# Attention: the shares of both heads turned by VectorE's blocks and DMAs, with second PSUM banks and ScalarE copies

## The chip, the cores and the metric

The kernel runs on one core of a Trainium2 chip. The metric is the device time of one execution in microseconds, lower is better. TensorE is called PE here, VectorE DVE, ScalarE ACT, GpSimd POOL and SyncE SP. SP issues nearly all DMAs.

## What is computed

Two layers on 16 sequences of 512 tokens, 128 wide. Layer 0 is a Mamba block (state-space scan over 16 states) and 8 experts. Layer 1 is attention and then 48 experts that each choose their tokens. The change is mostly in layer 1's attention:

```python
x = x + mamba(layernorm(x));  x = x + experts8(layernorm(x))
x = x + attention(layernorm(x))
#   xn = rms_norm(x) * (gamma + 1)
#   q, k, v = xn @ w_qkv               16 heads of 64; q * 64 ** -0.5
#   attn = softmax(q @ k.T)            512 x 512 per head and sequence
#   out = (attn @ v, heads side by side) @ w_out
x = x + experts48_expert_choice(layernorm(x))
```

## The kernel before, in words

The program has three stages, one after the other: `mamba_and_experts` (to about 1185 us of the profiled execution), `attention` (to about 3045 us), and `chosen_experts`. Each engine runs its own list of instructions in order, with semaphores between them.

**Attention.** All is float32. The unit of work is g, 0 to 31 in a sequence ("batch" below): a pair of heads (g // 4) for one tile of 128 queries (g % 4). There are 16 batches, so 128 pairs and 512 units. PE's list goes in steps of two units (g even):
- `score(g+2)`, `score(g+3)`: both heads' 128x512 scores into one of two PSUM buffers `s_ps`. Each waits until the exponentials of the unit two before it have been taken (`exped`).
- `turn(g)`: PE transposes the first head's 128x512 shares into `pt_ps` (four transposes). They wait for the scaled shares (`evened_first` from POOL, or `evened_act` from ACT).
- `misc`: one of the projections q, k, v of a later pair, each into the one bank `m_ps`, in turn; the out-projection of the batch before at g = 10, its row turn at 14, its logits at 18, the next batch's `norm_turn` at 26.
- `weigh(g-8)`, `weigh(g-7)`: shares times v, both heads, 32 matmuls; LAG = 8 units.
- `turn(g+1)` and another projection.

DVE does `maxes` (the rows' maxima straight from `s_ps`), `invert` (one over the sums), `block_turn` (for the second head only: a 128x512 transpose in 32x32 blocks), the copies of q, k and v out of PSUM, the residual, the norms and the logits' keys. ACT does `exps` (two exponentials of 128x512 a unit, with their sums), `turn_half` (copies the turned first head out of PSUM), `even` (scales the first head's shares of odd units) and `o_copy`. POOL's `even` scales the second head's shares of all units and the first head's of even ones. SP's `move(n)` puts the blocks of pair n in their places: 16 DMAs of 32 partitions x 2 KB, after all four `block_turn`s of the pair and after the `weigh`s of pair n-2, whose buffer it reuses. `weigh` of a pair's first unit waits for `moved`.

**The head of the kernel.** SP issues 21 loads on one semaphore, and every engine waits for all of them. Then batch 0 of the Mamba stage goes through its preparation (norm, projections, convolution, softplus) with nothing to overlap it; POOL does the norm, the series, delta and du.

Of the kernel before, what the change touches and what calls it, by code (L numbers as in the profile page):

```python
# [7 lines left out]
F32 = mybir.dt.float32  # L8
# [63 lines left out]
def mamba_and_experts(nc, c, cst, x_all, decay_home, hc_home, NB):  # L72
# [7 lines left out]
    with ExitStack() as ctx:  # L80
# [6 lines left out]
        def sem(name):  # L87
# [29 lines left out]

        stats = sb("stats", [P, TPB, 6], F32)
# [59 lines left out]
        loaded = sem("loaded")  # L178
        x_loaded = sem("x_loaded")
# [23 lines left out]
        soft_done = sem("soft_done")  # L203
        ser_done = sem("ser_done")
# [34 lines left out]
        NLOAD = 20  # L239
        loads = [(w_in[:, :, :], cst["w_in"]), (w_out[:, :, :], cst["w_out"]), (w_xp[:, :, :], cst["w_xp"]),  # L240
                 (w_dt[:, :, :], cst["w_dt"]), (conv_w[:, :, :], cst["conv_w"]), (conv_b[:, :], cst["conv_b"]),
                 (dt_b[:, :], cst["dt_b"]), (skip[:, :], cst["skip"]), (a_log[:, :, :], cst["a_log"]),
                 (pick_b[:, :, :], cst["pick_b"]), (pick_e[:, :, :], cst["pick_e"]),
                 (ident_b[:, :], cst["ident_b"]), (ident_f[:, :], cst["ident_f"]), (w_gate[:, :], cst["w_gate"]),
                 (b_gate[:, :], cst["b_gate"].partition_broadcast(P)), (w1[:, :, :], cst["w1"]),
                 (b1[:, :], cst["b1"]), (w2[:, :, :], cst["w2"]), (b2[:, :], cst["b2"]),
                 (rank8[:, :], cst["rank8"])]
        assert len(loads) == NLOAD
# [16 lines left out]
        def _(sp):  # L265
            sp.dma_start(x_all[:, 0:TPB, :], x_dram[:, 0:TPB, :]).then_inc(loaded, 16)
            for dst, src in loads:
                sp.dma_start(dst, src).then_inc(loaded, 16)
# [26 lines left out]
        def _(pool):  # L295
# [5 lines left out]
            pool.wait_ge(prepared, 6)  # L301
# [12 lines left out]
            def half_series(s):  # L314

                pool.wait_ge(soft_done, 5 * s + 4)
                pool.tensor_tensor(ser[:, :, :], ser[:, :, :], ex[:, :, :], ALU.mult).then_inc(ser_done, 1)

            def deltas(s, par):
                pool.wait_ge(lp_done, s + 1)  # L320
                pool.wait_ge(soft_done, 5 * s + 2)
# [64 lines left out]

            normalise(0)
            half_series(0)
            deltas(0, 0)
            dus(0, 0)  # L390
# [13 lines left out]
        def _(act):  # L404
            act.wait_ge(loaded, 16 * (NLOAD + 1))
            act.activation(a_exp[:, :, :], a_log[:, :, :], ACT.Exp).then_inc(prepared, 1)
            act.wait_ge(prepared, 6)
# [52 lines left out]
            def soft_exp(s):  # L460
# [3 lines left out]
                act.activation(dt_raw[:, :, :], dt_v[:, :, :], ACT.Relu).then_inc(soft_done, 1)  # L464
                act.wait_ge(soft_done, 5 * s + 1)
                act.activation(ex[:, :, :], ex[:, :, :], ACT.Exp, scale=-1.0).then_inc(soft_done, 1)

            def soft_half(s):
                act.wait_ge(soft_done, 5 * s + 3)
                wait(act, lp_done, s)  # L470
                act.activation(ser[:, :, :], ex[:, :, :], ACT.Copy, scale=-0.5, bias=1.0).then_inc(soft_done, 1)

            def soft_ln(s):
                act.wait_ge(soft_done, 5 * s + 3)
# [45 lines left out]
            def sequence(i, par, prep, post, tail):  # L520
                for n in range(NST):
# [26 lines left out]
                    if prep:  # L548
# [4 lines left out]
                        if n == 9:  # L553
                            soft_exp(i + 1)
                            soft_half(i + 1)
                    if post:
                        mix_copy(i - 1) if n == 3 else None
                        choice_copies(i - 1) if n == 7 else None

            norm_flip(0)  # L560
# [6 lines left out]
            proj_copy(0, 0)  # L567
            dt_copy(0)
# [3 lines left out]
            soft_ln(0)  # L572
            for n in range(3):
                decays(0, n, 0)
# [15 lines left out]
        def _(dve):  # L590
            dve.wait_ge(loaded, 16 * (NLOAD + 1))
            dve.wait_ge(prepared, 6)
            dve.tensor_scalar(a_neg[:, :, :], a_exp[:, :, :], -1.0, None, ALU.mult).then_inc(v_const, 1)
            dve.tensor_copy(scal[:, 0:8], conv_w[:, :, :].rearrange("p a b -> p (a b)")).then_inc(v_const, 1)
            dve.tensor_copy(scal[:, 8:10], conv_b[:, :]).then_inc(v_const, 1)
            dve.tensor_copy(scal[:, 10:12], dt_b[:, :]).then_inc(v_const, 1)
            dve.tensor_copy(scal[:, 12:14], skip[:, :]).then_inc(v_const, 1)
            dve.wait_ge(v_const, 5)
            for k in range(2 * TAPS):
                dve.tensor_scalar(conv_d[:, k, :], ident_b[:, :], scal[:, k:k + 1], None, ALU.mult).then_inc(v_const, 1)  # L600
            dve.wait_ge(v_const, 5 + 2 * TAPS)
# [19 lines left out]
            def log_part(s):  # L621
                dve.wait_ge(ser_done, s + 1)
                dve.wait_ge(soft_done, 5 * s + 5)
# [84 lines left out]

            sums(0)
            silu(0)  # L710
            log_part(0)
            sequence(0, 0, True, False, False)
# [13 lines left out]
        def _(pe):  # L726
            pe.wait_ge(loaded, 16 * (NLOAD + 1))
            pe.wait_ge(prepared, 6)
            pe.wait_ge(v_const, 5 + 2 * TAPS)
# [140 lines left out]
            norm_turn(0)  # L870
            x_half(0)
            convolve(0)
            z_half(0)
            project(0)
            dt_project(0, 0)
            pick(0, 0, 0)
# [18 lines left out]
def attention(nc, c, w, loaded, x_all, keys, logits_all, run_max, NB):  # L895
# [4 lines left out]
    with ExitStack() as ctx:  # L900
# [11 lines left out]
        T_RING = LAG + 2  # L912
# [40 lines left out]
        pt_ps = pb("pt_ps", [P, 2, TPB, P])  # L953
        o_ps = pb("o_ps", [P, SEQ])
# [9 lines left out]
        sq_step = sem("sq_step")  # L964
        sq_made = sem("sq_made")
        len_made = sem("len_made")
        len_step = sem("len_step")
# [17 lines left out]
        turned = sem("turned")  # L985
# [1170 lines left out]
```

## Time and profile before

| | us |
|---|---|
| median of 3 runs (lowest, highest) | 3572.11 (3563.35, 3572.82) |
| the profiled execution | 3567.54 |
| its span | 3565.7 |
| PE busy | 3057.8 (86%) |
| DVE busy | 2648.7 (74%) |
| POOL busy | 2364.4 (66%) |
| ACT busy | 2320.6 (65%) |

Busy time is a mean over three stages with different limits. What a change to attention is worth must be read from that stage's own stretches: which engine is busy all the time there, and what it does between one unit and the next. Pitch, in what follows, is the time from the start of one instruction to the start of the next on its engine when nothing waits; it is a little under the duration that a row shows, since instructions overlap at their ends.

### The profile page before, as it was taken

Reading aid. Unit: us, or ns where it says so; the run is one execution under the profiler, and the core shown is the slowest. Engines: PE = TensorE matmul, PEld = TensorE weight load, DVE = VectorE, ACT = ScalarE, POOL = GpSimd, SP = SyncE. Lnnn points to the kernel's source line nnn. Section 1 sums busy time; section 2 is a strip of 40 time slices with the busy share of each in tenths; the row PEclk is TensorE's granted clock in tenths of the full one; section 3 lists DMA queues with packets and bytes.
Section 4 is the critical chain, followed back from the end, with each engine's and each line's share of the span. In section 5 each row is a group of like instructions: output and inputs, shape, how many; then the busy total and the mean of one; then the engine's idle time right before and its main releaser. Section 6 shows DMA issues by size and latency. Waiting matters only on the chain. (4 is left out here: it accounts for less than half of the span.)

```text
span 3565.7 us, 65520 instructions
## 1 busy us (share of the span) xinstructions
PE 3057.8 (86%) x23361; PEld 2072.5 (58%) x23361; DVE 2648.7 (74%) x4195; ACT 2320.6 (65%) x4485; POOL 2364.4 (66%) x1534
## 2 busy tenths in 40 slices
PE   3788888888887799999999999999999998547775
PEld 1344444444443577777777777777777776435543
DVE  4999999999997477777777777777777775786541
ACT  5788888888884476666666676666666675015543
POOL 3778778777775376667766676666766675007776
PEclk9999999999999899999999999999999999888887
DMA  3100100100100133333333333333333333104443
GB/s 123 41 30 24 37 34 24 36 30 30 36 31 7 43 83 79 80 80 81 79 81 80 78 82 80 81 80 75 85 80 79 79 83 78 39 6 80 89 93 67
DMA packets 173749, 222.90 MB, mean 63 GB/s; under 512 B 50336, under 2 KB 88992, under 8 KB 173344
## 3 DMA queue, kind: packets, MB, share of 16 engines
q1 hardware_dynamic: 155040, 204.28, 21.7%
q0 software_dynamic: 18432, 14.95, 2.9%
q8 instruction: 170, 2.79, 0.4%
q14 instruction: 107, 0.88, 0.1%
HBM read 68.34 MB, written 16.52 MB: 24 GB/s over the span
## 5 line engine op out<-in xcount | busy, mean ns | idle before, releaser
L1073 POOL TENSOR_SCALAR b_probs<-b_probs,b_inv 128x512 f32<-128x512 f32 x512 | 801.9, 1566 | 578.7 <-DVE b_inv L1245 578.7
L1113 ACT ACTIVATE b_probs<-b_s_ps,b_neg_max 128x512 f32<-128x512 f32 x1024 | 695.3, 694 | 456.2 <-DVE b_neg_max L1240 456.2
L341 POOL TENSOR_TENSOR choice_place<-a_h,a_c_row 128x1024 f32<-128x1024 f32 x256 | 545.6, 2134 | 233.7 <-DVE a_h L688 228.5
L1240 DVE TENSOR_REDUCE b_neg_max<-b_s_ps 128x2 f32<-128x1024 f32 x512 | 601.6, 1216 | 46.5 <-PE b_s_ps L1406 46.5
L688 DVE TENSOR_TENSOR_SCAN a_h<-key_home,a_drive 128x1024 f32<-128x1024 f32 x256 | 584.5, 2283 | 25.3
L783 PE MATMUL a_y_ps<-choice_place,a_ident_f 128*128 128x512 f32 x1024 | 509.6, 621 | 107.8 <-POOL choice_place L341 95.7
L1406 PE MATMUL b_s_ps<-b_k_t,b_q_t 64*128 64x256 f32 x4096 | 514.3, 390 | 2.7 <-ACT b_probs L1113 2.7
L1429 PEld LDWEIGHTS b_o_ps<-b_probs_t,b_v 128*64 128x64 f32 x4096 | 444.3, 138 | 121.3 <-issue 104.4
L1429 PE MATMUL b_o_ps<-b_probs_t,b_v 128*64 128x128 f32 x4096 | 505.8, 277 | 7.3 <-DMA b_moved_t<-b_blocks 6.0
L1429 PE MATMUL b_o_ps<-b_moved_t,b_v 128*64 128x128 f32 x4096 | 505.8, 277 | 0.0
L1406 PEld LDWEIGHTS b_s_ps<-b_k_t,b_q_t 64*128 64x128 f32 x4096 | 375.8, 187 | 151.2 <-ACT b_probs L1113 65.7
L1429 PEld LDWEIGHTS b_o_ps<-b_moved_t,b_v 128*64 128x64 f32 x4096 | 444.3, 138 | 0.0
L1126 ACT ACTIVATE b_probs_t<-b_pt_ps 128x512 f32<-128x512 f32 x512 | 306.3, 598 | 151.3 <-PE b_pt_ps L1415 151.3
L1076 POOL TENSOR_SCALAR b_probs<-b_probs,b_inv 128x512 f32<-128x512 f32 x256 | 400.4, 1564 | 0.0
L1415 PE MATMUL b_pt_ps<-attention_ident,b_probs 128*128 128x128 f32 x2048 | 335.1, 286 | 42.3 <-POOL b_probs L1076 38.7
L1252 DVE STREAM_TRANSPOSE b_blocks<-b_probs 128x512 f32<-128x512 f32 x512 | 356.0, 696 | 2.3 <-POOL b_probs L1073 2.3
L783 PEld LDWEIGHTS a_y_ps<-choice_place,a_ident_f 128*128 128x128 f32 x1024 | 183.3, 192 | 299.9 <-POOL choice_place L341 148.0
L681 DVE TENSOR_TENSOR a_drive<-a_du,a_b_ps 128x1024 f32<-128x1024 f32 x256 | 314.2, 1227 | 45.7 <-PE a_b_ps L776 18.4
L1415 PEld LDWEIGHTS b_pt_ps<-attention_ident,b_probs 128*128 128x128 f32 x2048 | 214.6, 141 | 179.6 <-POOL b_probs L1076 93.8
L1245 DVE RECIPROCAL b_inv<-b_sums 128x2 f32<-128x2 f32 x512 | 80.2, 159 | 240.1 <-ACT b_probs L1113 240.1
L482 ACT ACTIVATE key_home<-a_delta,a_a_neg 128x512 f32<-128x512 bf16 x256 | 183.2, 716 | 70.0 <-DVE a_h L688 62.4
L1113 ACT ACTIVATION_READ_ACCUMULATOR b_probs<-b_s_ps,b_neg_max 128x1 f32 x1024 | 215.4, 210 | 0.0
(230 smaller groups left out, 5144.2 us busy)
## 6 DMA issues: line engine op xcount, KB each, us to landing
b_moved_t<-b_blocks SPq DMA_DIRECT2D x2048, 64.0 KB, 2.0
a_c_row<-a_c_rows SPq DMA_DIRECT2D x64, 512.0 KB, 3.6
c_w<-in_e_w SPq DMA_DIRECT2D x48, 256.0 KB, 2.6
out<-x_all SPq DMA_DIRECT2D x16, 256.0 KB, 2.6
token_rows<-b_xl SPq DMA_DIRECT2D x16, 256.0 KB, 3.1
c_w<-in_e_w SPq DMA_DIRECT2D x48, 64.0 KB, 2.6
token_rows<-x_all SPq DMA_DIRECT2D x1, 1536.0 KB, 12.5
c_xg<-token_rows,c_slot_token POOLq DMA_INDIRECT x96, 2.7
```

The source lines that it names most:

```text
L341: pool.tensor_tensor(hc[:, n % 2, :, :], h[:, n % 4, :, :], c_row[:, n, :].unsqueeze(1).to_broadcast([P, 2, SEQ]), ALU.mult).then_inc(hc_m ...
L681: dve.tensor_tensor(drive[:, :, :], du[:, par, :, :], b_ps[:, :].unsqueeze(1).to_broadcast([P, 2, SEQ]), ALU.mult).then_inc(drove, 1)
L688: dve.tensor_tensor_scan(h[:, n % 4, :, :].rearrange("p a b -> p (a b)"), decay[:, n % 4, :, :].rearrange("p a b -> p (a b)"), drive[:, :, ...
L783: ins = pe.matmul(y_ps[:, k, :], ident_f[:, :], hc[:, n % 2, k, :], start=n == 0, stop=n == NST - 1)
L1073: pool.tensor_scalar(probs[:, g % 4, 1, :], probs[:, g % 4, 1, :], inv[:, g % 4, 1:2], None, ALU.mult).then_inc(evened_second, 1)
L1076: pool.tensor_scalar(probs[:, g % 4, 0, :], probs[:, g % 4, 0, :], inv[:, g % 4, 0:1], None, ALU.mult).then_inc(evened_first, 1)
L1113: ins = act.activation(probs[:, g % 4, h, :], s_ps[:, g % 2, h, :], ACT.Exp, bias=neg_max[:, g % 2, h:h + 1], accum_out=sums[:, g % 2, h:h ...
L1240: dve.tensor_reduce(neg_max[:, g % 2, :], s_ps[:, g % 2, :, :], AX.X, ALU.max, negate=True).then_inc(maxed, 1)
L1252: dve.transpose(blocks[:, n % 2, :, g % 4, :, :].rearrange("p k t q -> p t k q"), probs[:, g % 4, 1, :].rearrange("p (t k c) -> p t k c", ...
L1406: ins = pe.matmul(s_ps[:, g % 2, h, cols], q_t[own_rows, j % 2, t * P:(t + 1) * P], k_t[own_rows, j % 2, cols], start=half == 0, stop=half ...
L1415: ins = pe.transpose(pt_ps[:, g % 2, kt, :], probs[:, g % 4, 0, kt * P:(kt + 1) * P], ident[:, :])
L1429: ins = pe.matmul(o_ps[h * DH:(h + 1) * DH, t * P:(t + 1) * P], v[:, j % V_RING, kt, h * DH:(h + 1) * DH], shares, start=kt == 0, stop=kt ...
```

## The change

What it does in attention:
- `turn`, `turn_half`, `pt_ps` and `probs_t` go. `block_turn` on DVE turns both heads (two block transposes a unit); `blocks` and `moved_t` hold both heads, and `move` still issues 16 DMAs a pair, now 32 partitions x 4 KB each. `weigh` reads both heads from `moved_t` and waits for `moved` alone.
- The first head's shares of units g % 4 = 1 alone are scaled by ACT (one a pair, before two); POOL scales the others (seven of eight, before six).
- The PSUM banks set free give `o_ps` a second bank and q and v a bank of their own (`qv_ps`); k keeps `m_ps`.
- The q, k, v copies move from DVE to ACT. `invert(g+2)` follows each `block_turn(g)`. The batch's extra work sits at g = 12, 16, 20, 24 of PE's list.

At the head of the kernel: loads are issued in another order on four semaphores (the first tokens, six small ones, three early weights, the rest), batch 0's norm, series, delta and du move from POOL to DVE, two dummy activations load ACT's tables early. In the Mamba loop ACT's Relu moves behind Exp and the half series.

```diff
@@ mamba_and_experts
-        loads = [(w_in[:, :, :], cst["w_in"]), ...
+        small_loads = [ident_b, conv_w, conv_b, dt_b, skip, a_log]
+        early_loads = [w_in, w_xp, w_dt]
+        late_loads = [pick_b, ident_f, w_out, w_gate, b_gate, rank8, b2, pick_e, w1, b1, w2]
...
                 act.activation(ex[:, :, :], dt_v[:, :, :], ACT.Abs).then_inc(soft_done, 1)
-                act.activation(dt_raw[:, :, :], dt_v[:, :, :], ACT.Relu).then_inc(soft_done, 1)
...
+            def soft_relu(s):
+                act.activation(dt_raw[:, :, :], dt_v[:, :, :], ACT.Relu).then_inc(relu_done, 1)
...
+            dve.wait_ge(x_first, 16)
             sums(0)
+            constants_made()
+            first_norm()
             silu(0)
+            first_series()
             log_part(0)
+            first_delta()
@@ attention
-        probs_t = sb("probs_t", [P, T_RING, TPB, P])
-        blocks = sb("blocks", [P, 2, TPB, TPB, TPB, BLOCK])
-        moved_t = sb("moved_t", [P, 2, TPB, TPB, TPB, BLOCK])
+        blocks = sb("blocks", [P, 2, TPB, 2, TPB, TPB, BLOCK])
+        moved_t = sb("moved_t", [P, 2, TPB, 2, TPB, TPB, BLOCK])
...
-        pt_ps = pb("pt_ps", [P, 2, TPB, P])
-        o_ps = pb("o_ps", [P, SEQ])
+        o_ps = pb("o_ps", [P, 2, SEQ])
+        qv_ps = pb("qv_ps", [P, SEQ])
         m_ps = pb("m_ps", [P, SEQ])
...
-        AT_PROJECT, AT_ROW_FLIP, AT_LOGITS, AT_FLIP = 10, 14, 18, 26
+        AT_PROJECT, AT_ROW_FLIP, AT_LOGITS, AT_FLIP = 12, 16, 20, 24
...
@@ SP, move(n)
-                        sp.dma_start(moved_t[k * BLOCK:(k + 1) * BLOCK, n % 2, a, :, :, :],
-                                     blocks[a * BLOCK:(a + 1) * BLOCK, n % 2, k, :, :, :]).then_inc(moved[n % 2], 16)
+                        sp.dma_start(moved_t[k * BLOCK:(k + 1) * BLOCK, n % 2, a, :, :, :, :],
+                                     blocks[a * BLOCK:(a + 1) * BLOCK, n % 2, k, :, :, :, :]).then_inc(moved[n % 2], 16)
@@ POOL, even(i, g)
-                if g % 2 == 0:
+                if g % 4 != 1:
                     pool.tensor_scalar(probs[:, g % 4, 0, :], probs[:, g % 4, 0, :], inv[:, g % 4, 0:1], None,
@@ ACT
-            def turn_half(i, g, first):
...
+            def q_copy(n, j): ...
+            def k_copy(n, j): ...
+            def v_copy(n, j): ...
             def sequence(i, first, more):
+                for g in range(0, NU, 2):
+                    if g % 4 == 0:
                         even(i, g + 1)
+                    if more or g + 2 < NU:
+                        for ahead in (g + 2, g + 3):
+                            exps(i, ahead, 0)
+                            exps(i, ahead, 1)
+                    if g % 4 == 2:
...
+                            q_copy(i, j)
+                            k_copy(i, j)
...
+                            v_copy(i, j)
@@ DVE
             def block_turn(i, g):
...
+                for h in (1, 0):
...
+                    ins = dve.transpose(blocks[:, n % 2, :, h, g % 4, :, :].rearrange("p k t q -> p t k q"),
+                                        probs[:, g % 4, h, :].rearrange("p (t k c) -> p t k c", t=TPB, c=BLOCK))
+                ins.then_inc(blocked, 1)
...
             def sequence(i, first, more):
                 for g in range(NU):
+                    if g % 2 == 0 and (more or g + 2 < NU):
                         maxes(i, g + 2)
                         maxes(i, g + 3)
+                    block_turn(i, g)
+                    if more or g + 2 < NU:
                         invert(i, g + 2)
@@ PE
-            def turn(i, g, first):
...
             def weigh(i, g):
...
-                pe.wait_ge(turned_out, i * NU + g + 1)
                 if t == 0:
                     pe.wait_ge(moved[n % 2], MOVES * (n // 2 + 1))
                     pe.wait_ge(v_out, n + 1)
-                    pe.wait_ge(o_out, n) if n else None
+                    pe.wait_ge(o_out, n - 1) if n >= 2 else None
...
             def sequence(i, first, more):
+                for g in range(0, NU, 2):
+                    for ahead in (g + 2, g + 3):
                             score(i, ahead, first)
...
-                    turn(i, g, first)
-                    misc(i, g, first, more)
+                    for behind in (g - LAG, g - LAG + 1):
                             weigh(i, behind)
...
+                    project(i, g, first, more)
```

`project` issues q and k of a pair at g % 4 = 2, and v, then any out-projection, row turn, logits or `norm_turn`, at g % 4 = 0.

## Rows read from the trace of the kernel before

**Rows 1.** The page: busy time and share of the span, per engine.

```profile
PE 3057.8 (86%) x23361; PEld 2072.5 (58%) x23361; DVE 2648.7 (74%) x4195; ACT 2320.6 (65%) x4485; POOL 2364.4 (66%) x1534
```

**Rows 2.** Windows: stretch, length, PE, PEld, DVE, ACT, POOL; clock, DMA share, GB/s.

```profile
1527.30:1540.00 12.70, 12.70 (x127) 9.56 (x126) 9.05 (x15) 8.46 (x22) 7.83 (x6) 1.00 0.34 84
...
1565.50:1585.40 19.90, 19.82 (x190) 16.73 (x190) 10.66 (x18) 9.95 (x25) 10.47 (x8) 1.00 0.23 55
...
sum 112.60, PE 109.49 PEld 85.02 DVE 83.37 ACT 74.99 POOL 76.79; mean PE 13.69 PEld 10.63 DVE 10.42 ACT 9.37 POOL 9.60
...
2185.00:2190.00 5.00, 5.00 (x60) 4.47 (x60) 4.64 (x17) 3.56 (x9) 3.07 (x3) 1.00 0.43 105
```

**Rows 3.** PE's timeline: start, length, then the instructions merged.

```profile
1511.67 1.02 PE L1381 MATMUL b_m_ps<-b_xn_t,attention_w_q 128*128 128x512 f32 x2
1512.62 2.00 PE L1406 MATMUL b_s_ps<-b_k_t,b_q_t 64*128 64x256 f32 x16
...
1515.63 1.02 PE L1386 MATMUL b_m_ps<-b_xn_t,attention_w_k 128*128 128x512 f32 x2
...
1518.48 0.66 PE L1415 MATMUL b_pt_ps<-attention_ident,b_probs 128*128 128x128 f32 x4
1518.97 1.06 PE L1392 MATMUL b_m_ps<-attention_w_v,b_xn_t 128*128 128x128 f32 x8
1519.96 2.00 PE L1406 MATMUL b_s_ps<-b_k_t,b_q_t 64*128 64x256 f32 x16
1521.89 0.33 PE L1415 MATMUL b_pt_ps<-attention_ident,b_probs 128*128 128x128 f32 x1
...
1574.81 7.31 PE L1438 MATMUL b_m_ps<-attention_w_o,b_o_t 128*128 128x128 f32 x64
```

**Rows 4.** DVE's timeline: a plain stretch; the residual behind the out-projection.

```profile
1500.76 2.35 DVE L1240 TENSOR_REDUCE b_neg_max<-b_s_ps 128x2 f32<-128x1024 f32 x2
1503.02 0.70 DVE L1252 STREAM_TRANSPOSE b_blocks<-b_probs 128x512 f32<-128x512 f32 x1
1503.65 0.65 DVE L1231 COPY b_k_t<-b_m_ps 128x512 f32<-128x512 f32 x1
...
1582.16 0.69 DVE L1258 TENSOR_TENSOR x_all<-x_all,b_m_ps 128x512 f32<-128x512 f32 x1 [5.61 <-PE b_m_ps L1438]
```

**Rows 5.** Lines, 1250 to 3000 us: busy, mean ns, idle before and its releaser.

```profile
L1073 POOL TENSOR_SCALAR b_probs<-b_probs,b_inv 128x512 f32<-128x512 f32 x494 | 773.7, 1566 | 548.4 <-DVE b_inv L1245 548.4
...
L1245 DVE RECIPROCAL b_inv<-b_sums 128x2 f32<-128x2 f32 x494 | 77.3, 159 | 228.4 <-ACT b_probs L1113 228.3
```

**Rows 6.** ACT's timeline: two exponentials in a row.

```profile
1503.16 0.69 ACT L1113 ACTIVATE b_probs<-b_s_ps,b_neg_max 128x512 f32<-128x512 f32 x1
...
1503.83 0.70 ACT L1113 ACTIVATE b_probs<-b_s_ps,b_neg_max 128x512 f32<-128x512 f32 x1
```

**Rows 7.** SP's timeline, the moves' landing, and SP's waits from 1250 to 3000 us.

```profile
2181.41 8.14 SPq L1031 DMA_DIRECT2D b_moved_t<-b_blocks  x13
...
DMA to landing us min/median/max: 1.9/2.0/3.7
...
SPq L1028 <- PE b_o_ps L1429: 209.1, 100, 8.1
SPq L1031 <- DVE b_blocks L1252: 200.6, 108, 2.8
```

**Rows 8.** Timeline of the head of the kernel.

```profile
5.08 0.43 SPq L268 DMA_DIRECT2D a_a_log<-in_a_log  x1
...
15.72 0.18 DVE L593 TENSOR_SCALAR a_a_neg<-a_a_exp 128x32 f32<-128x32 f32 x1 [15.72 <-ACT a_a_exp L406]
...
21.72 1.04 POOL L312 TENSOR_TENSOR a_xn<-a_centred,a_rstd 128x512 bf16<-128x512 f32 x1
...
50.95 2.11 POOL L323 TENSOR_TENSOR a_delta<-a_dt_raw,a_lp 128x1024 bf16<-128x1024 bf16 x1 [1.36 <-DVE a_lp L625]
...
55.30 1.23 DVE L681 TENSOR_TENSOR a_drive<-a_du,a_b_ps 128x1024 f32<-128x1024 f32 x1 [4.42 <-POOL a_du L329]
```

More of the change, by code:

```diff
@@ L558, in sequence @@
                         choice_copies(i - 1) if n == 7 else None
+            act.activation(warm[:, :], eps_t[:, 0:1], ACT.Sigmoid)
             norm_flip(0)
@@ L567, in _ @@
             proj_copy(0, 0)
+            act.activation(warm[:, :], eps_t[:, 0:1], ACT.Exp)
             dt_copy(0)
@@ L1158, in sequence @@
                             o_copy(i - 1, NPAIR + j)
-                    if g == AT_FLIP and more:
-                        norm_flip(i + 1)
-            norm_flip(0)
+                    else:
+                        j = g // 4 + 1
+                        if j < NPAIR:
+                            v_copy(i, j)
+                        elif more:
+                            v_copy(i + 1, 0)
+                        if g == AT_ROW_FLIP and not first:
+                            row_flip(i - 1)
+                        if g == AT_FLIP and more:
+                            norm_flip(i + 1)
+            norm_flip(0)
+            q_copy(0, 0)
+            k_copy(0, 0)
+            v_copy(0, 0)
+            q_copy(0, 1)
+            k_copy(0, 1)
             for g in range(2):
@@ L1409, in score @@
                 ins.then_inc(scored, 1)
-            def turn(i, g, first):
-                pe.wait_ge(evened_act if g % 2 else evened_first, (i * NU + g) // 2 + 1)
-                pe.wait_ge(turned_out, i * NU + g - 1) if not first or g >= 2 else None
-                for kt in range(TPB):
-                    ins = pe.transpose(pt_ps[:, g % 2, kt, :], probs[:, g % 4, 0, kt * P:(kt + 1) * P], ident[:, :])
-                ins.then_inc(turned, 1)
             def weigh(i, g):
@@ L1492, in misc @@
-                if g == AT_FLIP and more:
-                    norm_turn(i + 1)
+                        project_v(i + 1, 0, n + 1)
+                    if not first and g in (AT_PROJECT, AT_ROW_FLIP, AT_LOGITS):
+                        pe.wait_ge(k_out, n + 1)
+                        out_project(i - 1) if g == AT_PROJECT else None
+                        row_turn(i - 1) if g == AT_ROW_FLIP else None
+                        logits(i - 1) if g == AT_LOGITS else None
+                    if g == AT_FLIP and more:
+                        norm_turn(i + 1, k_out, n + 1)
@@ L1495, in sequence @@
             def sequence(i, first, more):
-                for g in range(NU):
-                    for ahead in (g + 2, g + 3) if g % 2 == 0 else ():
+                for g in range(0, NU, 2):
+                    for ahead in (g + 2, g + 3):
                         if ahead < NU:
```

316 lines of the change are left out of this document (146 added, 170 removed).

## The prediction

> **What bounds the kernel now.** I read the page first: PE is the busiest engine, but 86% is a mean over three stages [rows 1]. So I cut one batch of attention into eight windows, one a pair: the first row is a plain pair, the second the one with the out-projection, then the sum of all eight. PE is busy in all of the plain pair's 12.70 us, and in 109.5 of the batch's 112.6 us; DVE has 83.4, POOL 76.8, ACT 75.0 [rows 2]. Sixteen batches of 112.6 make 1802 us, half the kernel, and PE's work is the length of it. The waits say the same: POOL and DVE idle for a value from the engine before them in the loop [rows 5], which costs nothing while PE is full. The head of the kernel is another matter: there nothing overlaps, and the first DVE instruction starts at 15.72 us, behind all 21 loads [rows 8].
>
> **What the change takes from PE.** From start to start, a turn is 1518.97 - 1518.48 = 0.49 us, two units' scores 1.93 (1521.89 - 1519.96), q 0.95, k and two units' sums 2.85 together, so 1.90 for the sums, v 0.99, the out-projection 7.3 [rows 3]. A batch has 32 turns: 16 us. PE's batch falls from 109.5 to 93.5. If PE alone set the time, 16 batches would give back 16 x (112.6 - 93.5) = 306 us. I don't believe in all of it, because the same work comes back elsewhere:
>
> - **DVE** gets 32 more block transposes a batch at a pitch of 0.63 and loses 24 copies at about 0.6 [rows 4]: 83.4 + 20.2 - 14.4 = 89.2 us.
> - **POOL** gets one more scaling a pair at 1.56 [rows 5]: 76.8 + 12.5 = 89.3 us. A pair is 7 scalings, 10.9 us.
> - **ACT** loses 32 turn copies and 8 scalings and gets 24 copies, all of about 0.6: 75 falls to about 65.
> - **SP** issues 16 moves a pair as before. Thirteen take 8.14 us, 0.63 each [rows 7]. It waited 410 us in some 124 pairs, 3.3 a pair, so 14.1 - 3.3 = 10.8 us a pair are issuing (10.1 plus a hiccup): 86 us a batch.
>
> PE 93.5, POOL 89, DVE 89, SP 86: four lists within 8%, tied in loops. So the next bound isn't one engine but the order in which they wait.
>
> **The loops of a plain pair.** PE's own work is 2 x 1.93 + 2 x 1.90 + 0.95 + 0.95 + 0.99 = 10.5. POOL's is 10.9. DVE: four maxima at 1.13, eight transposes at 0.63, four inverts at about 0.1 [rows 4, 5], 9.9. The move loop is the long one: after a pair's last block transpose, 16 issues (10.1 to 10.8) and a landing (2.0, with twice the bytes I take 2.3), some 12.4 us, then the pair's sums, and PE's list on to scores three pairs later (10.5), then maximum, exponentials (0.67 each [rows 6]), two scalings and transposes (9): 32 us for three pairs, 10.7 each. The reuse of `moved_t` gives 19 for two pairs, 9.5. All lie at 9.5 to 10.9, so a plain pair should take about 10.9 us instead of 12.7.
>
> **The batch's extra work.** It costs more than PE's share of it. DVE waits in order for the out-projection, 5.6 us today [rows 4], with its inverts queued behind, and POOL waits for those. I followed one batch with these durations, the origin at the end of the scores of unit 15 and each step starting at the latest of what its waits name. The out-projection (at g = 12) ends at 10.1. Meanwhile DVE stands at `residual`, so invert(15) comes at 12.2 instead of about 8, then the row statistics, and `maxes(16)` at 13.5. POOL starts unit 15 at 12.2, unit 16 at 17.1, unit 18 at 24.5, idle 7.4 us in all. Scores of unit 17 end at 12.0, of 19 at 18.5 (waiting for exponentials), of 21 at 25.8 (DVE's `row_norm` holds the maxima). From there PE is full to g = 24, where it waits 0.8 us for the move of pair 4; then 27 at 44.2, 31 at 57.5, the next batch's unit 3 at 68.8, 7 at 80.5, 11 at 91.2, 15 at 102.0. The moves of pairs 5, 6, 7 and of the next batch's first come 0.2 to 1.1 us late each. That is 102 us a batch, 8.5 more than PE's work: some 4 at the out-projection and the norms, the rest in POOL's pace and the moves. For handoffs I left out I add 1: **103 us**. Gain 16 x (112.6 - 103) = 154 us.
>
> **The copies** on ACT are placed one step ahead of their use and run while PE scores and DVE takes maxima; ACT idles 37.6 of the batch's 112.6 us [rows 2], waiting for maxima. I cost them at nothing; without that cover each would lengthen ACT's half of the loop by 0.6, at most 24 x 0.6 = 14 us a batch, and that would bring attention back to about today's pace. The second `o_ps` bank removes a wait that today ends early; nothing.
>
> **The head.** Loads are issued a little under 0.5 us apart (a_log's, the tenth, at 5.08 [rows 8]). The first tokens and the six small loads are issued by 4.0 and, with 2 us to land as a move has, are there at 6. DVE starts 9.7 us sooner. Its sums run before the constants, and POOL's 3.4 us of norm become 1.2 on POOL, hidden behind the constants, and 1.1 on DVE: xn, ready at 22.76 today, at about 9: 13.7 us. Behind it two table loads go off the path (1.3 and about 0.7), Relu likewise (1.0), and delta and du fall from 2.11 each on POOL [rows 8] to about 0.7 and 1.2 on DVE: 2.3. Together 19; I take **18**. Between 8 (if the first landings queue behind the later loads, or the rest of the tokens holds back the c rows) and 22. The shift should reach the end, as every later batch's start hangs on DVE's list of the batch before. Relu's move in the Mamba loop: no DVE work changes, nothing (from 5 us better to 5 worse).
>
> **The DMAs, where the trace of before doesn't show the new size.** Each move grows from 64 to 128 KB. During moves back to back (the last window) the 16 DMA engines are busy 0.43 of the time at 105 GB/s [rows 2]: twice the bytes would make it 0.86, still within the issue pitch. So I take the pitch as it is, with a landing 0.3 us later; the other end is that 105 GB/s is already all that 32 partitions give, 1.26 us a move. Pace per move decides: the change loses attention's whole gain at 14.1 / 16 = 0.88 us. The Trainium skill (Advanced Engine Details and Errata, section DMA Bandwidth Details) says that SBUF has 16 ports of 27.2 GB/s, each tied to 8 partitions. Estimated from that page, 32 partitions have four ports, 109 GB/s, and a move of 128 KB takes 1.2 us: by that rule the change is slower. The 105 GB/s of the row neither confirms nor refutes it, as the issue pitch alone would give the same.
>
> **The sum.** Profiled execution 3567.5 (span 3565.7 and 1.8 around it), near the median of 3572: 3567.5 - 154 - 18 = **3396 us**.
>
> **Rivals.**
> - *PE alone sets the pace* (the loops overlap better than by hand): 306 + 18, 3244. For it: PE is the largest of the four sums. Against: DVE's 5.6 us stand at the residual happens in any order. To half of the way, 3320.
> - *DVE, POOL and ACT form one loop that holds the old pace* (unit handed round: maximum, exponentials, invert, scaling, transposes): a batch of 108 to 112, 3475 to 3549. For it: POOL's 548 us of waiting for inverts [rows 5]. Against: that wait exists because PE is late; invert no longer waits behind two units.
> - *Moves slow down partly*, 0.75 to 0.88 us each: a pair of 12 to 14 us, a batch of 103 to 112, 3400 to 3549.
> - *Moves are bound by their 32 partitions* (the other side): 16 x 1.26 = 20.2 us a pair, 128 x 20.2 = 2586 instead of 1802: 3567.5 + 784 - 18 = 4333. It decides from 0.88 us a move. For it: 105 GB/s could be a ceiling. Against: the engines are idle for 57% of that very stretch [rows 2].
> - *The change doesn't do what it says* (PE waits as long for moves as it spent on turns): that is the third rival at its end.
>
> **Chances.** Forecast with a batch of 98 to 107 us (3316 to 3460): 0.62. PE's pace, 3240 to 3316: 0.09. Old pace by the engines' loop, to 3549: 0.09. Partly slower moves: 0.10. Bound by partitions: 0.10. The range leaves out the slower rival and the far half of the fast one: 3290 to 3500. Around 0.3% (11 us) is what a measurement of this kernel can tell from no change. Faster: 0.88; same: 0.02; slower: 0.10.
>
> **What would show it.** Right: windows of a plain pair near 10.9 us with PE busy about 97%; `block_turn` twice 512 at 0.70; POOL idle under 10% in plain pairs; SP's pitch still 0.63 with a DMA share near 0.85 during moves; the residual's wait on DVE near 5.6 us; the first drive near 37 us instead of 55.30. Wrong: sums (`weigh`) that wait for the moves in every pair, an SP pitch or a landing well above 0.63 and 2.3 us, the block transposes longer than 0.70 beside POOL's work, or PE's granted clock under 1.00 now that it has gaps.

## The result, and the profile after

| | before | after |
|---|---|---|
| median of 3 runs (lowest, highest), us | 3572.11 (3563.35, 3572.82) | 3455.52 (3452.36, 3457.92) |
| the profiled execution | 3567.54 | 3457.92 |
| its span | 3565.7 | 3456.1 |
| attention, first to last `maxes` | 1798.7 | 1711.7 |

The ratio is 0.968, 95% interval 0.9654 to 0.9706: 3.2% faster, 62 us slower than forecast (3457.9 against 3396). Of the 109.6 us between the spans, 22 were gained by the time attention takes its first maximum (1206.17 before, 1183.83 after), 87 in attention, nothing behind it. Of the 22, 19 are there at attention's first instruction on DVE (1185.14 and 1166.05) and belong to the head; 3 are gained in attention's own opening.

The page's first part, to be held against [rows 1]:

```profile
PE 2846.2 (82%) x21244; PEld 1899.0 (55%) x21313; DVE 2725.2 (79%) x4330; ACT 2187.2 (63%) x4231; POOL 2555.4 (74%) x1657
```

The turns have gone from PE and the scalings have come to POOL as expected. Now one batch of the kernel after, in windows cut at the scores of a pair's first unit, as in [rows 2] (stretch, length, PE, PEld, DVE, ACT, POOL; clock, DMA share, GB/s):

```profile
1503.60:1514.30 10.70, 10.70 (x111) 8.07 (x110) 9.43 (x17) 8.08 (x20) 10.09 (x7) 1.00 0.81 185
1514.30:1525.40 11.10, 10.68 (x109) 7.98 (x108) 9.86 (x17) 8.63 (x23) 11.06 (x8) 1.00 0.82 184
1525.40:1547.30 21.90, 17.94 (x173) 15.17 (x172) 9.76 (x16) 7.13 (x18) 10.55 (x7) 1.00 0.74 169
...
1572.40:1588.00 15.60, 11.77 (x112) 8.31 (x113) 14.97 (x33) 8.25 (x22) 13.01 (x9) 1.00 0.65 149
...
sum 107.20, PE 96.20 PEld 72.77 DVE 88.17 ACT 67.08 POOL 89.46; mean PE 12.03 PEld 9.10 DVE 11.02 ACT 8.38 POOL 11.18
```

The sums are those of the forecast: DVE 88.2 (89.2 expected), POOL 89.5 (89.3), ACT 67 (65), PE 96 (93.5; these windows fell by 13.3 us of PE's work, not by 16). The plain pairs shown (first two rows) take 10.7 and 11.1, PE busy in 10.7 of each. Over 13 batches plain pairs take 11.1 to 11.8, 11.4 in the mean (12.8 before), a little more than the 10.9 of the forecast and than PE's own work. What is far off is the third row, the pair with the out-projection: 21.9 us, of which PE works 17.9 and ACT only 7.1. Before, this pair took 19.9 with PE full [rows 2]. The last row shown, the pair with the keys and the next batch's norm, has DVE at 15.0 of 15.6.

Waits from 1250 to 2900 us (engine, line waited for; us in total, times, longest):

```profile
ACT b_probs L1154 <- DVE b_neg_max L1290: 329.6, 230, 4.0
POOL b_probs L1114 <- DVE b_inv L1295: 274.2, 101, 11.9
ACT b_o_t L1183 <- PE b_m_ps L1459: 182.4, 15, 12.8
DVE b_inv L1295 <- ACT b_probs L1154: 160.3, 15, 11.4
```

The last two are one event a batch. They are new: ACT waits 12 us for the out-projection, and DVE 11 us for ACT. The timeline of one such stretch, by engine (start, length, instruction, idle time before it and its releaser):

```profile
1428.56 7.31 PE L1459 MATMUL b_m_ps<-attention_w_o,b_o_t 128*128 128x128 f32 x64
1438.66 2.03 PE L1436 MATMUL b_s_ps<-b_k_t,b_q_t 64*128 64x256 f32 x10 [2.79 <-ACT b_probs L1154]
...
1422.72 0.60 ACT L1171 ACTIVATE b_k_t<-b_m_ps 128x512 f32<-128x512 f32 x1
1435.97 0.60 ACT L1183 ACTIVATE b_o_t<-b_o_ps 128x512 f32<-128x512 f32 x1 [12.64 <-PE b_m_ps L1459]
1436.46 0.71 ACT L1161 ACTIVATE b_probs<-b_probs,b_inv 128x512 f32<-128x512 f32 x1
1437.07 0.68 ACT L1154 ACTIVATE b_probs<-b_s_ps,b_neg_max 128x512 f32<-128x512 f32 x1
...
1426.07 1.29 DVE L1308 STREAM_TRANSPOSE b_blocks<-b_probs 128x512 f32<-128x512 f32 x2
1438.55 0.17 DVE L1295 RECIPROCAL b_inv<-b_sums 128x2 f32<-128x2 f32 x1 [11.18 <-ACT b_probs L1154]
1438.63 0.67 DVE L1314 TENSOR_TENSOR x_all<-x_all,b_m_ps 128x512 f32<-128x512 f32 x1
...
1438.91 1.57 POOL L1114 TENSOR_SCALAR b_probs<-b_probs,b_inv 128x512 f32<-128x512 f32 x1 [11.90 <-DVE b_inv L1295]
```

ACT comes to `o_copy(i, 0)` at 1423.3. That copy overwrites `o_t`, which the out-projection of the batch before still has to read, so it waits for `projected`. Behind it in ACT's list stand `even` and the exponentials of units 14 and 15, whose maxima have been there since 1426.1. Before, PE had the out-projection at g = 10 and ACT's copy came at g = 11, behind the exponentials. Now the out-projection is at g = 12 and the copy at g = 10, two units ahead of it. Everything else follows: no exponentials, no inverts on DVE, nothing for POOL, and PE, done at 1435.9, waits 2.8 us more for a free `s_ps`. The wait of DVE that I had forecast, at `residual`, has length zero here; it hides behind the longer one in front of it.

The moves and the waits around them (the page's DMA row, then waits of SP and of PE from 1250 to 2900 us), to be held against [rows 7]:

```profile
b_moved_t<-b_blocks SPq DMA_DIRECT2D x2048, 128.0 KB, 2.4
...
SPq L1072 <- DVE b_blocks L1308: 163.8, 88, 4.6
SPq L1069 <- PE b_o_ps L1450: 139.6, 16, 10.5
...
PE b_o_ps L1450 <- DMA b_moved_t<-b_blocks: 57.2, 66, 2.8
```

Twice the bytes cost 0.4 us of landing. One issue takes a median of 0.59 us as before, and a pair's 16 issues 10.8 us (10.6 before). But PE now stands for a move in 66 of some 120 pairs, 57 us in all; before, it did once in the whole kernel, for 6.0 us. The head of the kernel, against [rows 8]:

```profile
3.64 0.43 SPq L274 DMA_DIRECT2D a_a_log<-in_a_log  x1
3.75 0.87 DVE L628 BATCH_NORM_STATS2 a_stats<-x_all 128x6 f32<-128x128 f32 x4 [3.75 <-DMA x_all<-in_x]
...
7.35 1.11 DVE L733 TENSOR_SCALAR a_xn<-x_all,a_moments,a_rstd 128x128 bf16<-128x128 f32 x4
...
33.28 0.69 DVE L744 TENSOR_TENSOR a_delta<-a_dt_raw,a_lp 128x1024 bf16<-128x1024 bf16 x1
...
35.26 1.23 DVE L702 TENSOR_TENSOR a_drive<-a_du,a_b_ps 128x1024 f32<-128x1024 f32 x1
```

The first drive comes 20.0 us sooner (55.30 before).

### The profile page after: what moved, and what is told of

Same layout as the page of the kernel before. It is cut to its first block and busy times, and to the rows that moved or that the text cites. A ratio compares the mean times of both kernels' runs of the same rounds, so it can differ in the third digit from the quotient of the medians.

```text
span 3456.1 us, 60241 instructions
## 1 busy us (share of the span) xinstructions
PE 2846.2 (82%) x21244; PEld 1899.0 (55%) x21313; DVE 2725.2 (79%) x4330; ACT 2187.2 (63%) x4231; POOL 2555.4 (74%) x1657
## 5 line engine op out<-in xcount | busy, mean ns | idle before, releaser
L1114 POOL TENSOR_SCALAR b_probs<-b_probs,b_inv 128x512 f32<-128x512 f32 x512 | 801.3, 1567 | 293.7 <-DVE b_inv L1295 293.3
L1308 DVE STREAM_TRANSPOSE b_blocks<-b_probs 128x512 f32<-128x512 f32 x1024 | 667.3, 686 | 83.2 <-POOL b_probs L1117 54.6
L1436 PE MATMUL b_s_ps<-b_k_t,b_q_t 64*128 64x256 f32 x4096 | 552.1, 405 | 104.1 <-ACT b_probs L1154 98.6
L1117 POOL TENSOR_SCALAR b_probs<-b_probs,b_inv 128x512 f32<-128x512 f32 x384 | 601.9, 1568 | 0.0
L1450 PEld LDWEIGHTS b_o_ps<-b_moved_t,b_v 128*64 128x64 f32 x8192 | 461.5, 141 | 168.7 <-DMA b_moved_t<-b_blocks 110.5
L1693 POOL DMA_INDIRECT c_xg<-token_rows,c_slot_token x96 | 111.9, 1165 | 162.1 <-DVE c_slot_token L1993 133.2
L1183 ACT ACTIVATE b_o_t<-b_o_ps 128x512 f32<-128x512 f32 x128 | 77.5, 605 | 206.4 <-PE b_m_ps L1459 182.4
L1711 POOL DMA_INDIRECT out<-c_yw,c_slot_token x96 | 161.9, 1686 | 52.3 <-issue 25.6
L1295 DVE RECIPROCAL b_inv<-b_sums 128x2 f32<-128x2 f32 x512 | 62.8, 123 | 161.8 <-ACT b_probs L1154 161.8
L1744 ACT ACTIVATE c_hid<-c_h_ps,choice_b 128x256 f32<-128x256 f32 x192 | 88.2, 473 | 154.0 <-PE c_h_ps L1832 153.3
L496 ACT ACTIVATE key_home<-a_delta,a_a_neg 128x511 f32<-128x511 bf16 x256 | 180.8, 706 | 0.0
```

The source lines that it names most:

```text
L1114: pool.tensor_scalar(probs[:, g % 4, 1, :], probs[:, g % 4, 1, :], inv[:, g % 4, 1:2], None, ALU.mult).then_inc(evened_second, 1)
L1117: pool.tensor_scalar(probs[:, g % 4, 0, :], probs[:, g % 4, 0, :], inv[:, g % 4, 0:1], None, ALU.mult).then_inc(evened_first, 1)
L1308: ins = dve.transpose(blocks[:, n % 2, :, h, g % 4, :, :].rearrange("p k t q -> p t k q"), probs[:, g % 4, h, :].rearrange("p (t k c) -> p ...
L1436: ins = pe.matmul(s_ps[:, g % 2, h, cols], q_t[own_rows, j % 2, t * P:(t + 1) * P], k_t[own_rows, j % 2, cols], start=half == 0, stop=half ...
L1450: ins = pe.matmul(o_ps[h * DH:(h + 1) * DH, j % 2, t * P:(t + 1) * P], v[:, j % V_RING, kt, h * DH:(h + 1) * DH], moved_t[:, n % 2, :, h, ...
L1711: pool.indirect_dma_start(out=out, out_offset=bass.IndirectOffsetOnAxis(ap=slot_token[:, e, h:h + 1], axis=0), in_=yw[:, e % 4, h, :], in_ ...
```

## The experiments

Each ratio is to runs of the kernel before on the same chip: median 3565.56 us on the first (late copy, POOL's list, half the bytes, old head), 3566.74 on the second (both edits, copies on DVE, the changed kernel again, four moves on ACT), 3565.96 on the third (old head and changed kernel again). "A batch" is the mean over 13 batches from the end of unit 15's scores to the same point of the next batch, worked out from the score records of each trace. The first chip did not run the changed kernel. Its medians elsewhere are 3455.5, 3456.2 and 3448.0, so the differences from it that are given for the first chip, counted from 3455.5, are known to some 8 us.

### The wait of ACT at the first copy of the sums

```diff
                         j = (g - LAG) // 4
-                        if j >= 0:
+                        if j > 0 or (j == 0 and first):
                             o_copy(i, j)
...
+                        if g == AT_PROJECT and not first:
+                            o_copy(i, 0)
```

> The changed kernel with one edit: ACT copies the first pair's sums of a batch (the copy that waits for the batch before's out-projection) at g = 12, behind the exponentials of units 14 and 15, instead of at g = 10 ahead of them. Theory A: this copy, which stands 12.8 us in ACT's list, is what makes the pair with the out-projection take 21.6 us; behind the exponentials that pair falls to the 18.5 us of the hand schedule, so 15 x 3 = 45 us less than 3455: 3410. Rival B: DVE's residual, which waits for the same out-projection, takes the copy's place and the pair stays above 20.5 us: 3440 or more.

Measured: 3404.13 us (ratio 0.9546, 0.953 to 0.9562), 51 less than the changed kernel. The waits of that kernel, and the same place in its timeline:

```profile
DVE x_all L1316 <- PE b_m_ps L1461: 146.1, 16, 26.6
ACT b_o_t L1183 <- PE b_m_ps L1461: 98.8, 15, 6.6
```

```profile
1532.63 0.60 ACT L1176 ACTIVATE b_v<-b_qv_ps 128x512 f32<-128x512 f32 x1 [0.52 <-PE b_qv_ps L1424]
1539.84 0.60 ACT L1183 ACTIVATE b_o_t<-b_o_ps 128x512 f32<-128x512 f32 x1 [6.61 <-PE b_m_ps L1461]
...
1539.78 0.69 DVE L1316 TENSOR_TENSOR x_all<-x_all,b_m_ps 128x512 f32<-128x512 f32 x1 [8.10 <-PE b_m_ps L1461]
```

ACT now takes all exponentials of units 14 and 15 before it waits. The waits that the chain of events had swallowed come out: DVE at `residual` for 8.1 us. The stretch from unit 15 to unit 19 falls from 22.9 to 19.1 us, the batch from 108.7 to 105.2. The wait at `o_copy` was the mechanism, and at 51 us it is worth most of the 62 that the forecast missed.

### POOL's list a quarter shorter

```diff
@@ POOL, even(i, g)
-                if g % 4 != 1:
+                if g % 2 == 0:
@@ ACT, sequence
-                    if g % 4 == 0:
-                        even(i, g + 1)
+                    even(i, g + 1)
```

> The changed kernel, with POOL scaling the first head's shares of even units alone and ACT those of odd units, as before the change (POOL 6 scalings a pair, not 7; ACT 2, not 1). Theory A: POOL (7 x 1.54 = 10.8 us a pair) sets the pace of plain pairs; without one scaling they fall to PE's 10.5, and late POOL work no longer holds the block transposes: 25 to 50 us less, 3405 to 3430. Rival B: the moves or PE set the pace and nothing changes (within 10 us of 3455). Rival C: the second scaling on ACT stands ahead of the exponentials and costs more: 3465 or more.

Measured: 3405.75 us (ratio 0.9552, 0.9536 to 0.9568), 50 less than the changed kernel, the lower edge of what the theory allowed. A batch takes 104.9 instead of 108.7 us, though the out-projection's stretch stays (22.5). The time at the keys and the norm falls, 15.0 to 13.6 and the stretch ahead of it 13.6 to 12.4, and so do the plain pairs with their neighbours (unit 31 to 15 of the next batch), 45.4 to 44.4. At the keys and the norm DVE's small operations are shorter as well. From the lines of 1250 to 2900 us, first the kernel after, then this one (busy, mean ns, idle before):

```profile
L1284 DVE TENSOR_SCALAR b_xn<-x_all,b_moments,b_xscale 128x128 f32<-128x128 f32 x60 | 24.8, 567 | 0.0
L1355 DVE COPY key_home<-b_number 128x96 uint16<-128x96 uint16 x30 | 13.3, 444 | 0.0
L1349 DVE TENSOR_TENSOR b_number<-b_number,x_all 128x192 int32<-128x192 int32 x15 | 10.5, 703 | 0.5
L1357 DVE TENSOR_REDUCE b_high<-x_all 128x48 f32<-128x192 f32 x15 | 6.9, 459 | 0.0
```

```profile
L1354 DVE COPY key_home<-b_number 128x96 uint16<-128x96 uint16 x32 | 6.4, 201 | 0.0
L1348 DVE TENSOR_TENSOR b_number<-b_number,x_all 128x192 int32<-128x192 int32 x16 | 6.1, 382 | 0.6
```

The copies take 201 ns again and the additions 382, as in the kernel before (200 and 382); `b_xn` hardly gets shorter (534). How much of the 50 us is this and how much POOL's shorter list (10.9 to 9.4 us a pair) the run doesn't separate in these stretches. The 1.0 us from unit 31 to 15 has none of these small operations in it, so some 15 us of the 50 can't come from them.

### Both edits

> Both edits together: ACT copies the first sums of a batch at g = 12 behind the exponentials, and POOL scales six of a pair's eight shares, ACT two. Alone they took 51 and 50 us off the changed kernel's 3455. Theory: they are two causes, the wait at the out-projection's pair (some 3 us a batch) and POOL's list in the others (some 3 us a batch), and they add up: 3340 to 3370 us, a batch of 101 to 102 us. Rival: both shorten the same idle time of POOL, so that the second gives little on top of the first: 3385 to 3405 us.

Measured: 3362.21 us (ratio 0.9424, 0.9408 to 0.944). This is 94 less than the changed kernel on the same chip, where 51 and 50 would give 101: nearly the sum, so two causes, as the theory had it. A batch takes 102.5 us, a little over the 101 to 102 expected.

### Half the bytes per move

```diff
-                        sp.dma_start(moved_t[k * BLOCK:(k + 1) * BLOCK, n % 2, a, :, :, :, :],
-                                     blocks[a * BLOCK:(a + 1) * BLOCK, n % 2, k, :, :, :, :]).then_inc(moved[n % 2], 16)
+                        sp.dma_start(moved_t[k * BLOCK:(k + 1) * BLOCK, n % 2, a, 1, :, :, :],
+                                     blocks[a * BLOCK:(a + 1) * BLOCK, n % 2, k, 1, :, :, :]).then_inc(moved[n % 2], 16)
```

> The changed kernel, with 64 KB moves again: only the second head's blocks are moved, and both heads' sums read those (the first head's shares are left out of the sums). Both block transposes, the 16 issues and all else stay. Theory A: moves are paced by their issue, so the bytes cost only the landing (2.4 to 2.0 us): at most 20 to 30 us less, 3425 to 3455. Rival B: the doubled bytes are what makes PE wait for moves (about 150 us of such waits between 1250 and 2900 us): 80 to 130 us less, 3325 to 3375.

Measured: 3433.35 us (ratio 0.9633, 0.9617 to 0.9649), 22 less than the changed kernel. The kernel leaves the first head's blocks out of the moves, and both heads' sums read the second head's. The window of 1500 to 2500 us, the kernel after, then this one:

```profile
1500.00:2500.00 1000.00, 905.28 (x8704) 687.90 (x8706) 814.57 (x1544) 623.38 (x1571) 831.73 (x563) 0.98 0.71 161
...
1500.00:2500.00 1000.00, 914.37 (x8852) 693.32 (x8849) 823.27 (x1556) 627.28 (x1582) 840.52 (x569) 0.98 0.34 85
```

The DMA share halves from 0.71 to 0.34, the landing goes back from 2.4 to 2.0 us, and 16 issues take 10.6 us instead of 10.8; a batch is 1.5 us shorter, and PE's waits for moves fall from 57 to 42 us (the 150 us of the expectation add PE's 57 and the 93 of its weight loads, which run side by side). So the doubled bytes aren't free, but they cost some 22 us (15 to 22 by the three medians of the changed kernel) and not the whole gain.

### Fewer issues on SP

On top of both edits, the four moves of a pair that stay in their partitions are issued by ACT.

```diff
+            def own_moves(n):
+                act.wait_ge(blocked, TPB * (n + 1))
+                act.wait_ge(summed, TPB * (n - 1)) if n >= 2 else None
+                for a in range(GROUPS):
+                    rows = slice(a * BLOCK, (a + 1) * BLOCK)
+                    act.dma_start(moved_t[rows, n % 2, a, :, :, :, :],
+                                  blocks[rows, n % 2, a, :, :, :, :]).then_inc(moved[n % 2], 16)
...
+                    if g % 4 == 0 and (g or not first):
+                        own_moves(i * NPAIR + g // 4 - 1)
```

> The kernel with both edits, and four of a pair's 16 moves (those that stay within their partitions) issued by ACT instead of SP. Theory: SP's 16 issues, 10.8 us a pair, are by then the longest list beside PE's 10.5, and with 12 of them (8.1 us) moves end 2 to 3 us sooner: 10 to 40 us less than the kernel with both edits. Rival on the other side: each issue takes ACT 0.6 us, 2.4 us a pair in the loop from maximum to exponential to scaling, and the pair grows by part of it: 20 to 150 us more. Rival between: the moves' chain has slack, and nothing changes by more than 10 us.

Measured: 3338.86 us (ratio 0.9357, 0.9341 to 0.9374), 23 less than with both edits and the fastest version of the study. Its windows over one batch, and the page's rows of its moves:

```profile
1575.10:1585.80 10.70, 10.70 (x111) 8.07 (x110) 9.84 (x17) 8.79 (x23) 9.29 (x6) 1.00 0.80 188
1585.80:1596.60 10.80, 10.73 (x111) 8.04 (x110) 9.94 (x17) 8.89 (x24) 9.40 (x7) 1.00 0.87 201
...
1607.30:1625.10 17.80, 17.80 (x174) 15.17 (x176) 9.57 (x17) 9.16 (x24) 12.36 (x8) 1.00 0.84 195
...
sum 100.40, PE 95.69 PEld 72.93 DVE 87.90 ACT 72.11 POOL 78.25; mean PE 11.96 PEld 9.12 DVE 10.99 ACT 9.01 POOL 9.78
```

```profile
b_moved_t<-b_blocks SPq DMA_DIRECT2D x1536, 128.0 KB, 3.1
b_moved_t<-b_blocks ACTq DMA_DIRECT2D x512, 128.0 KB, 4.0
```

PE's waits for moves from 1250 to 2900 us, with both edits, then this kernel:

```profile
PE b_o_ps L1451 <- DMA b_moved_t<-b_blocks: 57.3, 77, 5.2
...
PE b_o_ps L1464 <- DMA b_moved_t<-b_blocks: 20.1, 22, 6.7
```

Each move lands later (3.1 and 4.0 us instead of 2.4), yet the set is complete sooner: SP's part of a pair takes 9.3 us instead of 10.8, and from a pair's last block turn to its last landing it is 12.0 us instead of 12.9. PE's waits for moves fall by 37 us. In the plain pairs and in the out-projection's PE is full. What is left, 4.7 us a batch, lies mostly in the pairs with the row turn and the norm.

### The copies back on DVE

The changed kernel, with `q_copy` and `k_copy` on DVE behind the fourth block turn of a pair and `v_copy` behind the second.

```diff
@@ ACT, sequence
-                            q_copy(i, j)
-                            k_copy(i, j)
...
-                            v_copy(i, j)
@@ DVE, sequence, behind block_turn(i, g) and invert(i, g + 2)
+                    if g % 4 == 3:
...
+                            q_copy(i, j)
+                            k_copy(i, j)
...
+                    if g % 4 == 1:
...
+                            v_copy(i, j)
```

> The changed kernel with the copies of q, k and v back on DVE (q and k behind the fourth block turn of a pair, v behind the second). Theory: DVE's list of a plain pair grows from 9.9 to 11.8 us and becomes the longest, so the move to ACT, whose cost I put at nothing, is what lets the transposes fit: 3500 to 3570 us. Rival: DVE has room while it waits for scores and exponentials, and the copies are as free there as on ACT: within 10 us of the unchanged copy of this call.

Measured: 3521.07 us (ratio 0.9873, 0.9857 to 0.9889), 65 more than the changed kernel. One batch:

```profile
1516.10:1527.80 11.70, 10.93 (x110) 7.99 (x110) 11.25 (x20) 6.60 (x19) 10.80 (x7) 1.00 0.79 180
1527.80:1539.70 11.90, 11.01 (x110) 8.03 (x110) 11.44 (x20) 6.80 (x19) 10.81 (x7) 1.00 0.71 163
...
sum 112.60, PE 100.11 PEld 75.44 DVE 100.06 ACT 55.26 POOL 90.16; mean PE 12.51 PEld 9.43 DVE 12.51 ACT 6.91 POOL 11.27
```

The plain pairs are 11.8 us with DVE at 96%. DVE could take the block transposes because it gave up the copies: without that part the change would have given 46 us instead of 111 (3566.7 to 3521.1 and to 3456.2).

### The head, and the changed kernel again

Here `mamba_and_experts` is that of the kernel before, and attention that of the kernel after. This kernel ran on the first and the third chip, the unchanged kernel after on the second and the third.

> The changed kernel's attention behind the whole Mamba stage of before (old order of loads, POOL's norm, series, delta and du of batch 0, Relu ahead of Exp). It prices the head by itself: 18 to 20 us more than the changed kernel, 3474. Rival: the attention stage starts in another alignment and gives part back: under 10 us more.

> The changed kernel itself once more, so that the others have it on the same chip: 3450 to 3462 us. The kernel with the old head, 3465 us, then stands 18 to 20 us above it if the head gives what its first drive shows, unless chips differ by a few us.

> The changed attention behind the old head and the old Mamba loop once more, now on one chip with the changed kernel. Attention's first maximum came 17.4 us later with the old head (1201.47 against 1184.02), but the medians of two chips lie only 9 us apart (3465.2 and 3456.2). Theory: the head's gain reaches the end whole, and the 9 us are differences of chips and of the last stage's clock: 15 to 20 us above the changed kernel. Rival: part of it is lost behind attention's start: 6 to 12 us.

> The changed kernel as the reference of this call: 3450 to 3462 us; the old head above it by 15 to 20 us (theory) or by 6 to 12 us (rival).

Measured, in this order of time: with the old head 3465.2 (ratio 0.9725, 0.9709 to 0.9741) and later 3470.74 us (0.9733, 0.9719 to 0.9746); with the new one 3456.16 (0.9692, 0.9676 to 0.9708) and 3448.02 us (0.9662, 0.9649 to 0.9676). Beside each other on one chip, the head gives 22.7 us; across the first two chips 9. The first maximum of attention comes 17.5 and 18.8 us later with the old head. Behind it the same attention code took 1701.2, 1704.9, 1705.3, 1703.1 and 1711.7 us in five profiled executions, so a few microseconds at the end are no statement on the head. The pair on one chip is above the 15 to 20 us of the theory, the pair across chips within the 6 to 12 of the rival, that part of it is lost behind attention's start; neither range holds both. So 18 us that reach the end lie between the two pairs, and how much of the 18 arrives is known to 5 to 9 us, no better. What the second PSUM banks, the place of the inverts and the places at g = 12, 16, 20 and 24 gave by themselves, no run shows.

## Why the prediction was right, and where it wasn't

The direction and the mechanism held: PE gave up the turns, DVE, POOL and SP took them at the expected busy times, plain pairs fell from 12.8 to 11.4 us, and the moves didn't collapse. The size was short: attention gave 90 us, its opening included, and not 154. The time lies in the forecast's own 3316 to 3460 by 2 us (3457.9), and that is luck: the batch that goes with it, 98 to 107 us, was missed (108.7), and a base that was too small brought the total back in. By the steps of the prediction:

- **The schedule by hand** failed most at one step. "Origin at the end of the scores of unit 15" against the trace, mean of 13 batches:

| from, to (end of scores of unit) | by hand | after | late copy | both edits |
|---|---|---|---|---|
| 15 to 19 | 18.5 | 22.9 | 19.1 | 19.0 |
| 19 to 27 | 25.7 | 25.4 | 26.3 | 25.2 |
| 27 to 31 | 13.3 | 15.0 | 15.1 | 13.6 |
| 31 to 15 of the next batch | 44.5 | 45.4 | 44.8 | 44.7 |
| a batch | 102.0 | 108.7 | 105.2 | 102.5 |

 4.4 of the 6.7 us lie in the first row. I followed DVE's wait at `residual` and not the other instruction that waits for `projected`, ACT's `o_copy(i, 0)`. The out-projection moves from g = 10 to 12, while ACT's copy, which stood at g = 11, goes to 10 and not behind it. The run with the late copy shows it. Its batch is still 3.2 us longer than the schedule, 1.8 of them in the third row.
- **The durations of the small operations**: I took them from the kernel before. Beside POOL's scalings they took up to twice as long. That this makes the 1.7 us of the third row is argued: with POOL's list shortened the row falls to 13.6, but that run shortens POOL's own work too.
- **The base of the sum** was mis-sized the other way. The eight windows of 112.6 us covered a little less than a batch; score to score it is 113.7 in the kernel before. With the right base the sum would have been 18 us lower, so the schedule itself fell short by more than the 62 us of the total: 5.7 us a batch against the 103 taken, 91 us in 16 batches. Of the 11 us by which 91 - 18 is above 62, the head (19 for 18) has 1 and attention's opening 3; the rest lies in the first and last batches, which the sum took to be like the others.
- **"POOL idle under 10% in plain pairs"**: right in the two shown (10.09 of 10.7 us busy, 11.06 of 11.1). **"The residual's wait stays near 5.6"**: wrong as it stands, zero in the kernel after, because DVE was held 11.2 us just ahead of it; with the late copy it is 8.1, longer than forecast, since DVE is done earlier.
- **Moves**: pitch 0.63 held; landing 2.4 against 2.3; DMA share 0.81 against 0.85. That the change loses its gain at 0.88 us a move was never near. Yet two signs of being wrong came in part: PE stands for a move in 66 of some 120 pairs, 57 us, and its granted clock is 0.98. The schedule had the moves 0.2 to 1.1 us late in five pairs of eight, so it had this wait, some 3 to 4 us a batch. The Trainium skill page that I weighed (Advanced Engine Details and Errata, section DMA Bandwidth Details) ties each port to 8 partitions; the rival drawn from it, 1.2 us a move, fell by this trace: four moves in a row read the same 32 partitions at 0.63 us each, 131 KB / 0.63 us = 208 GB/s. Another page (the Trainium skill, SBUF — State Buffer, section Door 1: The DMA port swizzle) says that partitions 0 to 31 reach eight ports, about 218 GB/s; estimated from it a move takes 0.60 us. The trace's 208 GB/s agree with that, though they show no ceiling, as moves of half the bytes have the same pitch.
- **The copies** at nothing: right, and the cover was worth having. Back on DVE they cost 65 us.
- **The head**: 18 taken; 19 to 20 us at the first drive and 19 at attention's first instruction against the kernel before, 17.5 and 18.8 at its first maximum with only the head exchanged. xn is ready at 8.5 (9 forecast), since the first tokens landed at 3.75 and DVE didn't stand for the constants.
- **The rivals**: "the engines' loop holds the old pace" gave 108 to 112 us a batch, and the batch of 108.7 lies in it. The 3475 us it gave for 108 is missed because of the base above. Its reason, a loop of maximum, exponential and scaling that holds the old pace in every pair, wasn't what happened: plain pairs are 1.4 us faster, and one misplaced instruction makes half of what the schedule missed. It has a part in the rest: one scaling less a pair on POOL is worth 50 us. "Moves slow down partly" covers the measured batch and time too, but not by its reason, since the pitch stayed at 0.63.

## What to carry to other kernels

When a step is moved in one engine's list, look up every instruction that waits for it, on all engines, and move those with it or behind what must not wait; a buffer that is reused (here `o_t`) is such a waiter though no data flow shows it. A schedule followed is worth its hour (it gave 102.0 us, and the kernel with the misplaced copy mended took 105.2; that POOL relieved as well brings 102.5 is no merit of the schedule, which had POOL's longer list), but only if it steps through all the engines and not the bound ones alone. When four lists are within 10% of each other, every one is worth relieving: the late copy, POOL's share and SP's issues gave 51, 43 and 23 us one after the other.

## What the runs showed of the hardware

- **Small DVE operations beside a busy POOL.** From the lines of DVE in each kernel: copies of 128x96 uint16 went from 200 ns (before) to 444 and back to 201 with POOL's list shortened; additions of two SBUF tensors from 382 to 703 and back to 382; a reduction of the same tile stayed at 459 (477 before), and the block transposes at 686 (696). The Trainium skill (SBUF — State Buffer, section Who interferes with whom) says that copies and tensor-scalar operations in their fast modes, and operations with two SBUF inputs, contend with GpSimd for a port pair, and reductions don't. The trace agrees for these, and within one trace too: in the kernel after, the copies of both kinds (first and second of a key) that no scaling of POOL overlaps take 199 ns (5 of them), the others 361 (59), and `b_xn` 341 (4) and 567 (60). In the kernel before no scaling overlapped a `b_xn` (327 ns); with POOL's list shortened 60 still are overlapped, and it stays at 534. An overlap alone doesn't set the length, though: the additions take 357 to 360 ns or 723 to 729 and nothing between, in this trace and five others (before, late copy, POOL's list, both edits, four moves on ACT), long wherever a scaling of POOL began 0.16 to 0.18 us before them, short where it began 0.8 us before or earlier. The means of 382 and 703 are mixtures of the two; what the shorter list changed is the moment at which they meet a scaling. That the waits for this port pair are the cause is argued from it and was not tried by itself. POOL's own scalings kept their 1567 ns.
- **The clock.** In some of the batches PE's clock falls when it has stood behind the out-projection, and in some when it has stood behind the next batch's norm. Three windows of the kernel after, then the timeline there, then scores behind the norm:

```profile
1652.00:1656.00 4.00, 2.69 (x25) 2.49 (x23) 0.00 (x0) 1.22 (x3) 0.00 (x0) 1.00 0.49 112
1656.00:1660.00 4.00, 2.48 (x14) 1.88 (x16) 2.64 (x9) 3.15 (x9) 2.27 (x2) 0.80 0.02 4
1660.00:1664.00 4.00, 4.00 (x38) 2.81 (x37) 3.73 (x9) 1.95 (x6) 4.00 (x4) 0.77 0.01 2
```

```profile
1657.47 3.33 PE L1436 MATMUL b_s_ps<-b_k_t,b_q_t 64*128 64x256 f32 x16 [2.79 <-ACT b_probs L1154]
...
1479.33 3.03 PE L1436 MATMUL b_s_ps<-b_k_t,b_q_t 64*128 64x256 f32 x16 [1.96 <-ACT b_probs L1154]
```

 Two units' scores take 3.33 us there instead of the 2.00 at the full 2.4 GHz; part of them ran at 1.2. The granted clock over 1500 to 2500 us is 0.98 in the kernel after, 0.99 with either of the two edits, and 1.00 in the kernel before, with both edits and in the fastest version, whose PE has no such gap behind the out-projection. A stall on another engine thus costs PE somewhat more than the stall. An estimate from 0.98: at most 20 us of PE's work in those 1000 us, 2 us a batch, and what the edits gave includes a part of it.
- **Two queues for one set of moves** lengthen each landing (2.4 to 3.1 and 4.0 us) and still finish the set sooner (12.0 us behind the last block turn instead of 12.9).
